# Preparing the weights inside the first normalisation, with its loops unrolled and the large expert matrix fetched earlier

## What was changed

The function `prepare_weights` goes. A class `Weights` holds its tiles and gives its steps as methods, which the engines' programs of `normalise_a` call between their slots; the products share one PSUM bank. The loops of `normalise_a` are written out for all slots. Some steps change the engine: the scaling by ln_w goes from VectorE to GpSimd, and copies out of PSUM go from VectorE to ScalarE. Three copies of a row over four tiles become one with a broadcast. A root on ScalarE stands at the start. The transfer of `wd`, with a semaphore of its own, goes behind the second quarter of x, followed by `late`, `rows` and `bd`, then the third and fourth quarters. The experts' biases lie on eight partitions of 128 instead of one of 1024, and their three parts are put into one row by eight transfers instead of one.

Of the methods that stand below with their head alone, `vector_first` has three memsets, `vector_small` the reductions of wg and w1 and the bound of b1, `vector_bounds` two operations on 128x4, `vector_bias` the three bf16 rows of `bias_ffn`, `vector_scales` the scales, their reciprocals and `m_g`; `tensor_first` makes p_qk, p_w, p_bias and p_b (sixteen passes), `tensor_second` p_v and p_len (six); `scalar_second` takes one root and copies into `wv_aug`; `gpsimd_scaled` multiplies w_ffn_t by lnw and `gpsimd_all` is the all-reduce. The slots in the diff are, in this order, those of VectorE, GpSimd, ScalarE and TensorE.

```diff
-def slots(eng, tail, slot, ahead=0, head=2):
...
+class Weights:
...
+        self.bank = k.ps("w_bank", [P, 512], ctx)
...
+    def vector_first(self, dve):
...
+    def vector_large(self, dve):
+        dve.wait_ge(k.wd_in, 16)
+        nc.vector.tensor_reduce(self.own[:, 1:2], k.wd[:].rearrange("p c e d -> p (c e d)"), AX.X, ALU.max,
+                                apply_absolute_value=True).then_inc(s["owned"], 1)
+        dve.wait_ge(s["iotas"], 1)
+        nc.vector.tensor_scalar(k.before_row[:], k.before_row[:], 0.0, None, ALU.is_gt)
+        nc.vector.tensor_scalar(k.upto[:], k.upto[:], 0.0, None, ALU.is_ge)
...
+    def vector_small(self, dve):
...
+    def vector_bounds(self, dve):
...
+    def vector_bias(self, dve):
...
+    def vector_scales(self, dve):
...
+    def scalar_square(self, act):
+        act.wait_ge(k.late_in, 16 * LATE_PARTS)
+        nc.scalar.activation(self.square[:], k.w1[:], ACT.Square).then_inc(s["squared"], 1)
...
+    def scalar_first(self, act):
+        act.wait_ge(s["first"], 1)
+        nc.scalar.activation(self.m_raw[:], self.p_qk, ACT.Copy, scale=D ** -0.5).then_inc(s["m_ready"], 1)
+        nc.scalar.activation(k.w_ffn[:], self.p_w, ACT.Copy, scale=D ** 0.5)
+        nc.scalar.activation(self.bound[:, 0, :], self.p_b, ACT.Sqrt, scale=float(D)).then_inc(s["rooted"], 1)
+        nc.scalar.copy(self.row[:, 2, :], self.p_bias).then_inc(s["staged"], 1)
+        act.wait_ge(s["m_ready"], 1)
+        nc.scalar.activation(self.m_square[:], self.m_raw[:], ACT.Square, accum_out=self.m_length[:, 0:1])\
+            .then_inc(s["m_squared"], 1)
...
+    def scalar_second(self, act):
...
+    def tensor_first(self, pe):
...
+    def tensor_second(self, pe):
...
+    def gpsimd_scaled(self, pool):
...
+    def gpsimd_all(self, pool):
...
+            rows(0)
+            sp.dma_start(k.early[:], io["early"]).then_inc(early_in, 16)
+            rows(1)
+            sp.dma_start(k.wd[:], io["wd"]).then_inc(k.wd_in, 16)
+            for to, of in ((k.late[:], io["late"]), (k.rows[:], io["rows"])):
                 sp.dma_start(to, of).then_inc(k.late_in, 16)
+            sp.dma_start(k.bd[:], io["bd"]).then_inc(k.late_in, 16)
+            for i in range(2, X_PARTS):
+                rows(i)
...
             def slot(i, b):
                 if has(i, 0):
                     normalise(i, b)
+                if i == 1:
+                    weights.vector_large(dve)
                 if has(i, 1):
                     scale(i - 1, 1 - b)
                 if has(i, 2):
                     lows(i - 2)
                 if has(i, -2):
                     measure(i + 2)
+                if i == 2:
+                    weights.vector_small(dve)
+                elif i == 5:
+                    weights.vector_bounds(dve)
+                elif i == CHUNKS:
+                    weights.vector_bias(dve)
+                    weights.vector_scales(dve)
...
+                if i == 1:
+                    weights.gpsimd_scaled(pool)
+                elif i == CHUNKS - 2:
+                    weights.gpsimd_all(pool)
...
+            act.wait_ge(preset, 1)
+            nc.scalar.activation(norm[:, 1, 0:1], k.eps[:, 0:1], ACT.Sqrt)
...
+                if i == 2:
+                    weights.scalar_square(act)
+                elif i == 3:
+                    weights.scalar_first(act)
+                elif i == 5:
+                    weights.scalar_second(act)
...
+                if i == 3:
+                    weights.tensor_first(pe)
+                elif i == 5:
+                    weights.tensor_second(pe)
...
-                bd, parts = k.bd[0:1, :], [k.bd_three[0:1, i, :] for i in range(3)]
+                bd, parts = k.bd[:], [k.bd_three[:, i, :] for i in range(3)]
...
-            sp.dma_start(k.bd_parts[0:3, :], k.bd_three[:].rearrange("o i d -> o (i d)")).then_inc(k.blanked, 16)
+            for e in range(E):
+                sp.dma_start(k.bd_parts[0:3, D * e:D * e + D], k.bd_three[e:e + 1].rearrange("o i d -> o (i d)"))\
+                    .then_inc(k.blanked, 16)
```

More of the change, by code:

```diff
@@ L52 @@
 X_PARTS = 4
+LATE_PARTS = 3
 UNIT = 64.0
@@ L110, in peeled @@
         body(i, False)
-def slots(eng, tail, slot, ahead=0, head=2):
-    for i in range(head):
-        slot(i, i % 2)
-    with eng.Fori(head // 2, (CHUNKS - ahead) // 2) as i:
-        slot(2 * i, 0)
-        slot(2 * i + 1, 1)
-    for i in range(CHUNKS - ahead, CHUNKS + tail):
-        slot(i, i % 2)
 def has(i, lag):
@@ L209, in normalise_a @@
         x_stats = row_stats(k, "ax_", ctx)
+        weights = Weights(k, ctx)
         block = ctx.enter_context(nc.Block())
@@ L214, in _, with rows @@
             x = io["x"].rearrange("(t p) d -> p t d", p=P)
-            for i in range(X_PARTS):
+            def rows(i):
                 part = slice(T // X_PARTS * i, T // X_PARTS * (i + 1))
                 sp.dma_start(k.x[:, part, :], x[:, part, :]).then_inc(x_in[i], 16)
-                if i == 0:
-                    sp.dma_start(k.early[:], io["early"]).then_inc(early_in, 16)
-            for to, of in ((k.late[:], io["late"]), (k.rows[:], io["rows"]), (k.wd[:], io["wd"])):
+            rows(0)
[3 more added lines that the diff above has]
+            for to, of in ((k.late[:], io["late"]), (k.rows[:], io["rows"])):
                 sp.dma_start(to, of).then_inc(k.late_in, 16)
-            sp.dma_start(k.bd[0:1, :], io["bd"].rearrange("e d -> (e d)").unsqueeze(0)).then_inc(k.late_in, 16)
+            sp.dma_start(k.bd[:], io["bd"]).then_inc(k.late_in, 16)
+            for i in range(2, X_PARTS):
+                rows(i)
             prefetch(k, sp, adj, adj_in)
@@ L236, in _ @@
             nc.vector.memset(k.row_lo[:, :, D - 1:D], 0.0)
+            weights.vector_first(dve)
             groups_per_part = CHUNKS // X_PARTS
             def measure(g):
-                if isinstance(g, int) and g < 4 and g % groups_per_part == 0:
+                if g % groups_per_part == 0:
                     dve.wait_ge(x_in[g // groups_per_part], 16)
@@ L289, in slot @@
                     measure(i + 2)
-                if isinstance(i, int) and i == 1:
-                    for part in range(4 // groups_per_part, X_PARTS):
-                        dve.wait_ge(x_in[part], 16)
-            slots(dve, 2, slot, ahead=2)
+                if i == 2:
[5 more added lines that the diff above has]
+                    weights.vector_scales(dve)
+            for i in range(CHUNKS + 2):
+                slot(i, i % 2)
         @block.gpsimd
@@ L304, in _ @@
             nc.gpsimd.iota(k.upto[:], [[1, E], [-1, E]], base=0, channel_multiplier=0, allow_small_or_imprecise_dtypes=True)
-            nc.gpsimd.iota(k.before_row[:], [[1, P]], base=0, channel_multiplier=-1, allow_small_or_imprecise_dtypes=True)
+            nc.gpsimd.iota(k.before_row[:], [[1, P]], base=0, channel_multiplier=-1, allow_small_or_imprecise_dtypes=True)\
+                .then_inc(weights.s["iotas"], 1)
             def slot(i, b):
@@ L312, in slot @@
                     invert_rows(k, x_stats, pool, i + 2)
-            slots(pool, 0, slot, ahead=2)
+                if i == 1:
+                    weights.gpsimd_scaled(pool)
+                elif i == CHUNKS - 2:
+                    weights.gpsimd_all(pool)
+            for i in range(CHUNKS):
+                slot(i, i % 2)
         @block.scalar
         def _(act):
+            act.wait_ge(preset, 1)
+            nc.scalar.activation(norm[:, 1, 0:1], k.eps[:, 0:1], ACT.Sqrt)
             def lengths(g, b):
@@ L343, in slot @@
                     lengths(i, b)
-            slots(act, 2, slot)
+                if i == 2:
[4 more added lines that the diff above has]
+                    weights.scalar_second(act)
+            for i in range(CHUNKS + 2):
+                slot(i, i % 2)
         @block.tensor
@@ L379, in slot @@
                     turn(i - 1)
-            slots(pe, 1, slot)
+                if i == 3:
+                    weights.tensor_first(pe)
+                elif i == 5:
+                    weights.tensor_second(pe)
+            for i in range(CHUNKS + 1):
+                slot(i, i % 2)
 def attention(k, tag, adj, adj_in, adj_rows=None):
@@ L1881, in build @@
             k.wd = k.sb("wd_raw", [P, HC, E, D], ctx=span)
-            k.bd = k.sb("bd_row", [1, E * D], ctx=span)
+            k.bd = k.sb("bd_row", [E, D], ctx=span)
             adj, adj_in, _ = adjacency(k, "a_", span)
             normalise_a(k, adj, adj_in)
-            prepare_weights(k)
             attention(k, "a_", adj, adj_in)
```

217 lines of the change are left out of this document (104 added, 113 removed).

## What the kernel has to compute

```python
x = x + _L0_gnn_ref(_layernorm(x), adj, Wq, Wk)        # masked softmax attention, cosine scores
x = x + _L0_ffn_ref(_layernorm(x)[None], ln_w, ln_b, W, b)[0]   # 30 times: tanh, sigmoid, layernorm, linear
x = x + _L1_gnn_ref(_layernorm(x), adj, Wq, bq, Wk, bk, Wv, bv) # masked softmax attention, elu
x = x + _L1_ffn_ref(_layernorm(x)[None], W1, b1, Wg, bg, Wd, bd)[0]  # gelu, best of 8 experts
```

## Baseline

| | |
|---|---|
| Median of 3 runs | 1444.6 us (1444.59 to 1444.98) |
| The profiled execution's own time | 1447.59 us |
| Its span, first to last instruction | 1445.7 us |
| Mean granted TensorE clock | 0.976 of full |
| Busy: PE, DVE, ACT, POOL | 1303.1, 1285.7, 1130.1, 812.2 us |
| First normalisation | 0 to 60.24 us |
| Preparation of the weights | 60.24 to 72.45 us |
| First attention | from 72.45 us |

### Its profile

How to read it: one execution, slowest core, us unless ns; L and a number is a source line. 1 busy time by engine, 2 the same in 40 slices (tenths; PEclk the granted TensorE clock), 3 DMA queues, 4 the chain that set the end, 5 groups by cost and what they waited for, 6 DMA issues and landing times. The chain is left out here.

```text
span 1445.7 us, 27917 instructions
## 1 busy us (share of the span) xinstructions
PE 1303.1 (90%) x7739; PEld 796.2 (55%) x7739; DVE 1285.7 (89%) x2277; ACT 1130.1 (78%) x1768; POOL 812.2 (56%) x1046
## 2 busy tenths in 40 slices
PE   5588999999996999999999997899999999898895
PEld 4433444444442888888888885344444444333564
DVE  5789999999997999999999998689999999965753
ACT  5566776777774999999999996688787778767873
POOL 4156455455554999999999997113323333216554
PEclk9799999999997999999999999899999999999998
DMA  7044555555436996000000000355555555204330
GB/s 260 1 146 171 182 191 184 203 176 201 177 113 208 334 335 186 0 0 0 0 0 0 0 0 1 117 204 185 193 196 186 199 185 193 87 2 133 97 92 29
DMA packets 65742, 186.76 MB, mean 129 GB/s; under 512 B 4463, under 2 KB 47479, under 8 KB 49178
## 3 DMA queue, kind: packets, MB, share of 16 engines
q1 hardware_dynamic: 62682, 179.74, 36.4%
q0 software_dynamic: 3008, 6.37, 1.3%
HBM read 145.51 MB, written 41.49 MB: 129 GB/s over the span
## 5 line engine op out<-in xcount | busy, mean ns | idle before, releaser
L960 PEld LDWEIGHTS r_p_y<-w_ffn,r_z_t 128*128 128x128 f32 x1920 | 253.9, 193 | 6.4
L960 PE MATMUL r_p_y<-w_ffn,r_z_t 128*128 128x128 f32 x1920 | 253.9, 275 | 0.0
L1171 POOL TENSOR_TENSOR r_stat<-r_stat,minus_half 128x4 f32<-128x4 f32 x240 | 242.2, 1009 | 18.8
L566 POOL TENSOR_TENSOR b_lo<-b_prob,b_hi 128x1024 f16<-128x1024 f32 x32 | 80.0, 2499 | 252.1 <-ACT b_hi L537 252.1
L628 DVE SCALAR_TENSOR_TENSOR b_prob<-b_adj,b_prob 128x1024 f32<-128x1024 int32 x128 | 188.0, 1472 | 25.5 <-ACT b_prob L530 25.3
L628 DVE SCALAR_TENSOR_TENSOR a_prob<-a_adj,a_prob 128x1024 f32<-128x1024 int32 x128 | 187.0, 1462 | 17.9 <-ACT a_prob L530 17.9
L530 ACT ACTIVATE b_prob<-b_p_s,shift,g_unit 128x1024 f32<-128x1024 f32 x128 | 154.1, 1204 | 53.1 <-PE b_p_s L462 52.9
L530 ACT ACTIVATE a_prob<-a_p_s 128x1024 f32<-128x1024 f32 x128 | 131.1, 1024 | 72.6 <-PE a_p_s L462 72.6
L1096 DVE BATCH_NORM_STATS2 r_parts<-r_z 128x6 f32<-128x256 f32 x480 | 181.4, 419 | 1.3 <-ACT r_z L1028 1.3
L566 POOL TENSOR_TENSOR a_lo<-a_prob,a_hi 128x1024 f16<-128x1024 f32 x32 | 82.6, 2580 | 173.3 <-ACT a_hi L537 173.3
L1089 DVE SCALAR_TENSOR_TENSOR r_h<-r_tanh,r_p_y 128x512 f32<-128x512 f32 x240 | 163.9, 683 | 4.6 <-ACT r_tanh L1024 0.7
(11 more groups left out here) (287 smaller groups left out, 3011.6 us busy)
## 6 DMA issues: line engine op xcount, KB each, us to landing
a_adj<-in_adj_t SPq DMA_DIRECT2D x64, 1024.0 KB, 4.8
b_adj<-in_adj_t SPq DMA_DIRECT2D x64, 1024.0 KB, 4.8
sorted_rows<-blank SPq DMA_DIRECT2D x7, 4160.0 KB
x_got<-sorted_rows SPq DMA_DIRECT2D x46, 130.0 KB
sorted_rows<-blank SPq DMA_DIRECT2D x1, 4290.0 KB
x_rows<-in_x SPq DMA_DIRECT2D x4, 512.0 KB, 6.3
wd_raw<-in_wd SPq DMA_DIRECT2D x1, 2048.0 KB
late<-in_late SPq DMA_DIRECT2D x1, 756.0 KB
```

The costliest lines, as they stand in the source:

```text
L566: nc.gpsimd.tensor_tensor(lo[POOL_STEP][:], prob[POOL_STEP][:], hi[POOL_STEP][:], ALU.subtract).then_inc(s["lo_pool_ready"], 1)
L960: last = nc.tensor.matmul(out[:, D * t:D * t + D], z_t[g % R][:, P * t:P * t + P], k.w_ffn[:], start=False, stop=(t == TPC - 1), skip_grou ...
L1171: nc.gpsimd.tensor_tensor(stat[g][:, 1, :], stat[g][:, 0, :], k.minus_half[:], ALU.pow)\
```

## Expected

The weight preparation was taken as a VectorE chain with three engines nearly idle. Preparation -8.4 and biases -7.3 make -15.7 us: 1444.6 becomes 1428.9, given as 1429; own range 1426 to 1433, wide range 1425 to 1437.5.

## Timing with the edit

New time over old: 0.9928, so faster.

| | before | after |
|---|---|---|
| Median | 1444.98 us (5 runs, 1444.59 to 1449.14) | 1436.29 us (5 runs, 1433.31 to 1437.61) |
| Profiled execution, span | 1447.59, 1445.7 us | 1433.35, 1430.9 us |
| Mean granted clock of it | 0.976 | 0.978 |
| Attention's first matmul | 72.48 us | 64.68 us |

The ratio is 0.9928, with a 95% interval of 0.9912 to 0.9944: faster, as forecast, by 8.7 us at the medians where 15.7 were forecast. The median lies outside the forecast's own range of 1426 to 1433 us and inside the wide one of 1425 to 1437.5. The two profiled executions are 14.8 us apart in their spans, close to the 15.7. So most of the question is why the medians are closer together than the profiles; the experiments are about that.

A forecast was written before the change was run, and what follows sets the result against it.

The forecast's parts named there:

- hidden in name only: Rival: moved preparation simply lengthens the normalisation's slots, stage ending at 72.3 us; only the biases' 7.3 remain, 1437.3 us; 14%.
- biases that cost as much in the new shape: Rival in the first attention: GpSimd's bias instructions hold VectorE as long on eight partitions; 1436.2 us; 8%.
- the late matrix: Rival in slot 1: wd lands at 26.5 us, total 1442.8, slower if later still; 3% no change, 3% slower.
- the granted clock fell in slots 2 to 7: Sign in the normalisation that the prediction is wrong: TensorE's granted clock falls in these slots.
- wd started later than 14 us: Sign that the prediction is wrong: VectorE's wd reduction, forecast near 12.6 us, starts later than 14 us.
- The sum of the stage: Normalisation: its slots with the moved preparation lengthen by 3.5 us in all; with the removed block, -8.4 us.
- the square: Slot 2 of the normalisation: ScalarE's square of w1 ends some 0.5 us behind its neighbour, +0.5 us.
- slot 3 with its loop turn: Normalisation: sixteen TensorE passes make ScalarE wait 1.3 us, five small operations 1.1, together +2.4; loop turn saves 0.3.
- slot 5 with its: Normalisation: six TensorE passes make ScalarE wait 0.15 us, three small copies 0.5, together +0.65; loop turn saves 0.3.
- the tail: End of the normalisation: VectorE's bias splitting and scales take 4.2 us, 2.42 lie in its hole, +1.8 us.
- the table load: Slot 0 of the normalisation: a root at the start takes ScalarE's load early, -1.28 us; zero if VectorE becomes later.
- the low clock: Slot 3 of the normalisation: sixteen TensorE passes priced at the high clock; at the low clock 4.0 us more.

The follow-up runs named there:

- biases alone: Kernel before with only the experts' biases moved to eight partitions: 1439.93 us, ratio 0.9942 to the kernel before.
- old order of transfers: Changed kernel, but all parts of x load first and wd comes after the late weights and bias rows, as before: 1442.28 us, ratio 0.9968.
- TensorE kept busy: Changed kernel plus unread identity products on TensorE behind the turn in slots 1, 2, 4, 6, 7 and around the last turn: 1431.82 us, ratio 0.9900.
- products in all slots: Changed kernel plus unread identity products on TensorE behind the turn in every slot from 1 on and around the last turn: 1428.71 us, ratio 0.9881.
- the same without the early root: Changed kernel with unread TensorE products in every slot from 1 on, without ScalarE's root ahead of the loop: 1430.53 us, ratio 0.9868.
- no early root: Changed kernel without ScalarE's root ahead of the loop, so the table loads at the first group's root: 1438.09 us, ratio 0.9936.
- preparation alone: Changed kernel with the biases on one partition as before, leaving moved preparation, transfer order and unrolling: 1441.93 us, ratio 0.9959 to the kernel before.
- changed kernel again: The changed kernel repeated without any edit: 1435.61 us, ratio 0.9913 to the kernel before.
- rearranged version with products: Changed kernel with weights' products in groups 4 and 6, wd halved, small operations later, all-reduce a slot earlier, plus unread TensorE products: 1432.24 us, ratio 0.9897.

## Review

### Why the prediction was right, and where its sizes were off

**Direction and mechanism held.** Each step has its row: no block between normalisation and attention (64.35 us, the end of the low halves, to 64.68); one table load ahead of attention's; wd's reduction at 12.58; the hole on VectorE filled; the quarters within 0.2 us of the forecast; nothing moved behind row group 0. The number alone would not have shown it: 1436.3 lies beside the 1436.2 and 1437.3 of two rivals, and the rows have to tell them apart. Of the rivals, the one hidden in name only falls, since the stage ends at 64.35 and not at 72.3; biases that cost as much in the new shape fell at 7.3 us for the biases alone, the late matrix at 12.58. The old order of transfers bears out the price of its lateness: scale(0) came 5.3 us later than in the first execution, the total about 6. Two of the signs by which the text would have called itself wrong did show: the granted clock fell in slots 2 to 7, and wd started later than 14 us in two later executions (14.08 and 14.91).

**The sum of the stage, term by term.** The forecast had the last low halves 3.5 us later than before (60.24). With the clock held at 1.00 they end at 64.08, 3.84 later, and the root of each slot shows the parts: slots 0 to 2, 0.74 earlier (forecast 1.28); the square, 0.57 (0.5); slot 3 with its loop turn, 1.68 (2.4 less 0.3); slot 5 with its, 0.36 (0.65 less 0.3); the tail, 1.87 (1.8). ScalarE's wait in slot 3 was 1.23 (1.3). That the end agrees is in part luck. The scaling of `m_g` ran into GpSimd's last low half of the rows and took 1.26 us where it takes 0.28 in the profile after:

```profile
61.37 1.26 DVE L266 TENSOR_SCALAR m_g<-w_m_raw,g_scale 128x129 f32<-128x129 f32 x1
61.41 1.14 POOL L468 TENSOR_TENSOR row_lo<-a_f,row_hi 128x508 f16<-128x508 f32 x1 [6.94 <-issue]
```

Without that the low halves would have ended 2.9 us later than before, and the tail would be 0.89, as it was in the profile after (0.88). The forecast's 1.8 was thus too much by 0.9: VectorE's work there took 3.40 us (59.67 to 63.07) and not 4.2, mostly since a wide copy took 0.42 where four narrow ones had taken 0.62.

**First mis-sized term: the table load, -1.28.** The text named the case (zero if VectorE becomes the later one) and then counted the load in full. The case came true. Root(0) ended sooner, but scale(0) waited for the work on wd and started at 17.70, 1.32 us later than before (16.38), and ScalarE stood 1.09 us for the turn that follows. Root(2) comes 8.22 to 8.31 us behind scale(0) in both executions of the changed kernel, with TensorE kept busy, with products in all slots, and in the version without the early root: wd sets it, and the load is worth nothing there. That slots 0 to 2 got shorter all the same, by 1.02 us in the profile after, is luck: in the profile before kq(1) ran while the granted clock was 0.50 (16.6 to 20.0), and the turn waited for it. Two lines from the profile before, then kq(1) from that after:

```profile
16.38 0.17 DVE L260 TENSOR_SCALAR a_norm<-a_norm 128x8 f32<-128x8 f32 x1 [6.38 <-ACT a_norm L332]
16.87 3.52 PE L362 MATMUL a_p_kq<-early,a_f_t 128*128 128x256 f32 x8 [2.79 <-ACT a_f_t L341]
...
15.87 1.99 PE L536 MATMUL a_p_kq<-early,a_f_t 128*128 128x256 f32 x8 [1.09 <-ACT a_f_t L508]
```

It is luck too that wd was reduced at 12.58 where the text had 12.6, with an allowance of 1.4 in it: this is the earliest of the eight executions with this order of transfers, the others had 12.80 to 14.91, and the old order shows that what it is late is lost.

**Second: the granted clock in the slots.** The sum took kq and turns at 2.4 GHz, and named 4.0 us for the low clock without giving it weight. In the profile after the clock was low from 28.8 to 32.2: TensorE had worked 0.66 us between 25.36 and 28.15, waiting 1.39 for VectorE and 0.74 for ScalarE. From root(2) to root(3) it then took 6.61 us, against 5.66 with the clock up, and ScalarE's wait behind that grew to 1.96. In the next execution slot 4 was hit too: 9.70 us from root(3) to root(4), against 7.26. The low halves thus ended 4.1 and 6.4 us later than before. In the version with the biases alone, whose slots are those of before, the clock stood at 1.00 from 24 to 57 us.

That the low clock takes this time is shown by the extra products, and by all eight executions with the weights' products behind turn: from the start of scale(0), which goes with wd's landing, to the root of the last slot they take the longer the more of it is at the low clock.

| | scale(0) starts | to the last root | granted clock in it |
|---|---|---|---|
| products in all slots | 17.89 us | 37.44 us | 1.00 |
| the same without the early root | 17.71 | 38.77 | 0.96 |
| changed kernel | 17.70 | 38.89 | 0.96 |
| no early root | 17.58 | 39.45 | 0.91 |
| TensorE kept busy | 17.69 | 39.87 | 0.91 |
| preparation alone | 19.45 | 40.30 | 0.87 |
| changed kernel again | 17.95 | 40.92 | 0.87 |
| old order of transfers | 22.98 | 41.59 | 0.81 |

In the second row 0.95 us are the held scaling. The rearranged version with products takes 37.43 at 1.00, the same as the first row, so what it gains lies ahead: its scale(0) starts at 15.48, thanks to the halves of wd.

**Third: the start of the sum.** The saving was taken from a median of three runs, 1444.6, though the profiled execution, 1447.6, was nearer to the 1447.2 of the 50 runs: 2.6 us. The saving itself is 11.5 us by the medians of 50 and 11 runs, against 15.7. Together: 1447.2 less 7.3 for the biases and 5.3 for the preparation, each as measured alone, is 1434.6; the median of those 11 runs is 1435.7.

**What stays open.** The version with products in all slots is 7 us under the changed kernel by the medians, 6.3 when each is set against the kernel before on its own chip, and the intervals of the ratios still touch. Of this the normalisation shows 0.3 and 2.6 against its two profiles and the last stage 1.1 and 3.2. Its mean clock over six runs was 0.977 to 0.986, that of the changed kernel's eleven 0.973 to 0.982, so more of the span was at the high clock, but only one of the six was profiled, and where the rest of the 7 us lies is not shown. By its median it is the fastest of all versions, by its ratio the last one is; they are not told apart.

### What to carry to other kernels

Work moved into the gaps of a chain costs nothing only while the chain's own engine keeps its clock: where TensorE then waits longer between small products, price its instructions at both levels of the granted clock, and weight the low one by how long it stands. A gain at one link counts only as far as the next one to end: an early table load ahead of a late transfer took nothing off the path here. And make the absolute forecast from the execution whose rows were summed, or from a median of many runs; three runs were 2.6 us off here, over a fifth of what the change brought.

### What the runs showed of the hardware

- The all-reduce on GpSimd shows 0.39 us of its own, but in the profile after the engine stands idle for 5.53 us ahead of it and for 7.29 us behind it, waiting for nothing that the profile shows. The low half of the rows that follows starts at 62.98, though its input was ready at 53.62, and ends 0.23 us before VectorE's last low half. The forecast priced the all-reduce at 0.4. The Trainium skill, "Perfetto Trace Analysis", section "GPSIMD Engine Instruction", says that spans on this engine are not to be relied on, and that the spacing of starts is; these rows agree.
- Three short operations on VectorE were held by GpSimd's low half of the rows: the comparison on 128x128 at 16.91 took 0.76 us and ended at 17.67, with the low half's end at 17.63; beside nothing it takes 0.18. The scaling of 128x8 at 17.71 above took 1.12 instead of 0.17, and ended at 18.83, the low half at 18.80. The scaling of `m_g` at 61.37 took 1.26 instead of 0.28, and ended at 62.63, the low half at 62.55; the starts of these two lie 0.04 apart, too close to tell which came first. The Trainium skill, "SBUF — State Buffer", section "Who interferes with whom", has the later of these two engines wait for the whole instruction of the other where both use the ports that they share; these rows agree.
